# A two-layer graph kernel: ranks from each tile alone, with the preceding count put into row 0 of its mask

### What is the reference?

```python
# layer 0
h = relu(layernorm(x))
deg = sum(adj, axis=1)
x = x + concat([h, adj @ h / (deg + 1)]) @ W.T
# layer 1
h = relu(layernorm(x))
support = h @ weight
mask = (adj != 0)
rank = cumsum(mask, axis=1)
deg = rank[:, -1:]
k = minimum(deg, 100)
pos = rank - (deg - k)
w = mask * where(pos > 0, 0.5 ** (k - pos), 0)
x = x + w @ support + bias
```

### What does the change do?

Each rank now starts afresh in PSUM: one product with `here`, and none with the previous mask. Row 0 of the mask is replaced by the count of neighbours in the tiles that went before (`here` has -1 there). These counts are column sums over all tiles so far (`totals`, one pair of matmuls a tile, for a whole group in one PSUM bank); ScalarE copies them to SBUF in bf16 and two small DMAs on its queue put 4 rows into partition 0 of the mask. The ranks of the nodes in row 0 themselves are made by VectorE for a whole strip (`first_rows`) from a copy of these rows of `adj` (`rows_t`), and enter in the second phase as two more matmuls a strip.

Around it: masks and code buffers are rings of 3 (before 2 and 4), VectorE makes masks two groups ahead, groups are loaded in two halves of 1 MB, codes are stored from the sync queue, the row sums of 5 opening groups (before 2) are made on TensorE, the direct groups are chosen by group and not by blocks of 4 (53 in place of 48; 75 in place of 80 are stored), the direct products of a tile follow those of the next tile's rank, `h` needs no copy (`h_strip`) for the end of a strip, node order is reversed on the host, and loops are unrolled.

```diff
+RING = 3
+HALVES = 2
-PE_SUMS = 2
+PE_SUMS = 5
+DIRECT_GROUPS = (0, 2, 4, 6, 8, 10, 11, 12)
...
 # TensorE
-            def rank(s, b, g, k, first, start):
...
-                    if not start:
-                        prev = mask_at(g, k - 1) if k else mask_at(g + 1, GROUP - 1)
-                        for rows in halves:
-                            nc.tensor.matmul(rank_ps[c][rows, :], carry[:, rows], prev[:, cols], start=False, stop=True,
-                                             skip_group_check=True)
-                    for rows in halves:
-                        ins = nc.tensor.matmul(rank_ps[c][rows, :], here[:, rows], mask_at(g, k)[:, cols], start=start,
-                                               stop=True, skip_group_check=True)
-                    ins.then_inc(rank_done, 1)
+            def totals(n):
+
+                pe.wait_ge(mask_ready, n + 1)
+                if n:
+                    pe.wait_ge(before_ready, n)
+                for k in range(GROUP):
+                    tau = n % groups * GROUP + k
+                    for c in range(2):
+                        ins = nc.tensor.matmul(tot_ps[halves[c], :], later[:, tiles - 1 - tau:2 * tiles - 1 - tau],
+                                               mask[:, n % RING, k, chunks[c]], start=tau == 0, stop=True,
+                                               skip_group_check=True)
+                ins.then_inc(totals_done, 1)
+
+            def rank(n, k, c):
+                step = 2 * (GROUP * n + k) + c
+                if k == 0 and c == 0:
+                    pe.wait_ge(before_in[n % RING], 32 * (n // RING + 1))
+                if step >= 2:
+
+                    pe.wait_ge(relu_done, step - 1)
+                for rows in halves:
+                    ins = nc.tensor.matmul(rank_ps[c][rows, :], here[:, rows], mask[:, n % RING, k, chunks[c]], start=True,
+                                           stop=True, skip_group_check=True)
+                ins.then_inc(rank_done, 1)
...
+            totals(0)
+            waiting = []
+            for n in range(total):
+                s, g = divmod(n, groups)
+                for k in range(GROUP):
+                    rank(n, k, 0)
+                    l0(n, k)
+                    rank(n, k, 1)
+                    if k == 0 and n + 1 < total:
+                        totals(n + 1)
+                    for t in waiting:
+                        direct(t)
+                    waiting = [GROUP * n + k] if is_direct(n) else []
...
 # ScalarE
+            def fetch_before(n):
+
+                act.wait_ge(totals_done, n + 1)
+                if n % groups == 2 and n >= groups:
+
+                    act.wait_ge(rank_v_ready, n // groups)
+                nc.scalar.activation(before[:, n % RING, :], tot_ps[:], ACT.Copy).then_inc(before_ready, 1)
+
+            def put_before(n):
+
+                act.wait_ge(before_ready, n + 1)
                 for c in range(2):
+                    row = F * c + n % groups * GROUP
+                    act.dma_start(mask[0:1, n % RING, :, chunks[c]], before[row:row + GROUP, n % RING, :]
+                                  ).then_inc(before_in[n % RING], 16)
...
+                    relu(n, k, 0)
+                    if k == 1 and n + 1 < total:
+                        put_before(n + 1)
+                    relu(n, k, 1)
+                    if k == 0 and n + 1 < total:
+                        fetch_before(n + 1)
...
 # VectorE
+            def masks(n):
+                if n >= total:
+                    return
+                dve.wait_ge(adj_in[n % SLOTS], 16 * HALVES * (n // SLOTS + 1))
+                if n >= RING:
+
+                    dve.wait_ge(rank_done, 2 * GROUP * (n - RING + 1))
+                nc.vector.tensor_scalar(mask[:, n % RING].rearrange("p k i -> p (k i)"), adj[:, n % SLOTS, :], 0.0, None,
                                         ALU.not_equal).then_inc(mask_ready, 1)
...
+            def first_rows(e):
+
+                dve.wait_ge(adj_v_in, 16 * (e + 1))
+                dve.wait_ge(before_ready, (e + 1) * groups)
+                if e:
+                    dve.wait_ge(w_v_ready, e)
+                nc.vector.tensor_scalar(rank_v[:], adj_v[:], 0.0, MAX_NEIGH + 1.0, ALU.not_equal, ALU.mult
+                                        ).then_inc(dve_step, 1)
+                dve.wait_ge(dve_step, base(e) + 2)
+                nc.vector.tensor_tensor(rank_v[:], rank_v[:], before[:, ((e + 1) * groups - 1) % RING, :], ALU.subtract
+                                        ).then_inc(rank_v_ready, 1)
...
+            for n in range(6, total):
+                s, g = divmod(n, groups)
+                masks(n + 2)
+                if s and g in end_at:
+                    end_at[g](s - 1)
+                row_sums(n + 1)
+                if s and g == 3:
+                    residue(s - 1)
+                if n == groups - 2:
+                    scale_weight(setup_done - 6)
+                if g == groups - 2:
+                    fold(s)
+                if g == groups - 1:
+                    first_rows(s)
```

More of the change, by code:

```diff
@@ L49, with build_program @@
 UNSCALE = 2.0 ** (127 - MAX_NEIGH) / SUPPORT_SCALE
-PE_SUMS = 2
+PE_SUMS = 5
 SQUARES_FROM = 2
+SUPPORTS_AT = 10
 DVE_SHARE = 2560
-def build_program(nc, x_t, adj_t, w_t, weight, bias, out_t):
+DIRECT_GROUPS = (0, 2, 4, 6, 8, 10, 11, 12)
+def build_program(nc, x_t, adj_t, rows_t, w_t, weight, bias, out_t):
     strips, groups = adj_t.shape[0], adj_t.shape[1]
     tiles = groups * GROUP
[L59 to L96, removed]
@@ new lines, in build_program @@
+    total = strips * groups
+    assert tiles == strips * TILES == F and strips == len(DIRECT_GROUPS)
+    edges = [tiles * e // 64 for e in (0, 8, 16, 32, 48, 64)]
+    pieces = [(edges[q], edges[q + 1]) for q in range(5)]
+    first_direct = [groups - d for d in DIRECT_GROUPS]
+    stored_before = [sum(first_direct[:s]) for s in range(strips + 1)]
+    direct_before = [GROUP * sum(DIRECT_GROUPS[:s]) for s in range(strips + 1)]
+    stored_total = stored_before[strips]
+    direct_total = direct_before[strips]
@@ new lines, in is_direct, with stored_index, direct_index, own @@
+    def is_direct(n):
+        return n % groups >= first_direct[n // groups]
+    def stored_index(n):
+        return stored_before[n // groups] + n % groups
+    def direct_index(t):
+        s, k = divmod(t, tiles)
+        return direct_before[s] + k - GROUP * first_direct[s]
+    def own(s):
+        return slice(tiles - TILES * (s + 1), tiles - TILES * s)
+    def place(tau):
+        t = tau % TILES
+        return tau - t + t % (TILES // 2) * 2 + t // (TILES // 2)
+    codes = nc.dram_tensor("codes", (stored_total, P, GROUP * STRIP), U8, kind="Internal").ap()
@@ L224, in temporaries @@
             return [room[:, q * count * F:(q + 1) * count * F].rearrange("p (t f) -> p t f", f=F) for q in range(2)]
+        code_groups = [(s, g) for s in range(strips) for g in reversed(range(first_direct[s]))]
+        code_start = [stored_before[s] for s in range(strips)]
         block = ctx.enter_context(nc.Block())
@@ L275, in load_codes @@
[L275 to L307, removed]
+                sp.dma_start(bias_col[rows, :], bias.unsqueeze(1)).then_inc(par_in, 16)
@@ new lines, in store, with first_supports @@
+            def store(n):
+                m = stored_index(n)
+                sp.wait_ge(relu_done, 2 * GROUP * (n + 1))
+                sp.dma_start(codes[m], code[:, m % RING].rearrange("p k i -> p (k i)")).then_inc(code_out[m % RING], 16)
+            def first_supports(e):
+                sp.wait_ge(lo_done, e + 1)
+                for half in range(2):
+                    row = own(e).start + half * (TILES // 2)
+                    rows = support[0:1, own(e), :].rearrange("p (t half) f -> p half t f", half=2)[:, half]
+                    for c in range(2):
+                        sp.dma_start(support_v[F * c + row:F * c + row + TILES // 2, c, :], rows).then_inc(support_v_in, 16)
@@ new lines, in _ @@
+            for n in range(SLOTS, total):
+                old = n - SLOTS
+                sp.wait_ge(mask_ready, old + 1)
+                if old >= PE_SUMS:
+                    sp.wait_ge(deg_added, old + 1 - PE_SUMS)
+                for half in range(HALVES):
+                    sp.wait_ge(l0_done, HALVES * old + half + 1)
+                    load(n, half)
+                if not is_direct(old):
+                    store(old)
+                s = n // groups
+                if s and n % groups == SUPPORTS_AT:
+                    first_supports(s - 1)
+                if n % groups == groups // 2:
+                    if s:
+                        sp.wait_ge(rank_v_ready, s)
+                    sp.dma_start(adj_v[:], rows_t[s]).then_inc(adj_v_in, 16)
@@ new lines, in _ @@
+            for n in range(total - SLOTS, total):
+                if not is_direct(n):
+                    store(n)
+            for q in range(RING):
```

(164 more changed lines are left out.)

642 lines of the change are left out of this document (246 added, 396 removed).

### What did one profiled run look like?

The page is one execution under the profiler, slowest core; times in us unless marked ns, Lnnn a source line. Parts: engine busy times, 40 slices in busy tenths (PEclk is TensorE's granted clock), DMA queues, the critical chain, the costliest instruction groups (busy, mean ns, idle before and its releaser), DMA issues.

```text
span 1238.5 us, 22027 instructions
## 1 busy us (share of the span) xinstructions
PE 1204.3 (97%) x8146; PEld 551.3 (45%) x8146; DVE 1072.4 (87%) x577; ACT 703.3 (57%) x1174; POOL 17.2 (1%) x31
## 2 busy tenths in 40 slices
PE   3989999999999999999999999999999999999998
PEld 1534454445444544454444444444445444544443
DVE  5799989998998899889878997798778977898886
ACT  1655646665665566556555555455455555568885
POOL 2000000000000000000000000000000000000000
PEclk9999999999999999999999999999999999999999
DMA  8769978998896789768776896676667776368885
GB/s 343 272 261 408 374 271 339 375 376 319 337 375 259 288 340 382 285 261 340 295 255 244 324 341 239 246 280 264 248 235 272 273 256 231 110 224 309 291 308 175
DMA packets 44751, 359.94 MB, mean 291 GB/s; under 512 B 5568, under 2 KB 5568, under 8 KB 28288
## 3 DMA queue, kind: packets, MB, share of 16 engines
q1 hardware_dynamic: 32592, 314.98, 66.7%
q10 hardware_dynamic: 11520, 41.95, 10.9%
q0 software_dynamic: 560, 1.84, 0.4%
HBM read 312.61 MB, written 44.04 MB: 288 GB/s over the span
## 4 chain that ended last, share of the span: by engine, by line
PE 92%; DVE 4%; issue 2%; POOL 1%; DMA 1%; ACT 0%; ACTq 0%; SPq 0%; POOLq 0%; DVEq 0%
PE l L402 34%; PE rank_a L376 9%; PE rank_a L379 9%; PE rank_b L379 8%; PE rank_b L376 8%; PE part L500 7%; PE part L552 6%; PE rank_a L552 2%; PE rank_b L552 2%; PE tr L418 1%; PE sup L450 1%; DVE mask L855 1%; DVE deg_acc L867 1%; PE tr L426 1%; PE tr L478 1%
## 5 line engine op out<-in xcount | busy, mean ns | idle before, releaser
L402 PE MATMUL l<-adj,h_all 128*64 128x512 f32 x2048 | 528.6, 595 | 1.2 <-ACT neigh_t L627 1.2
L867 DVE TENSOR_TENSOR deg_acc<-deg_acc,adj 128x4096 f32<-128x4096 f32 x118 | 521.5, 4419 | 0.0
L855 DVE TENSOR_SCALAR mask<-adj 128x4096 bf16<-128x4096 f32 x128 | 293.3, 2291 | 87.3 <-PE rank_b L379 84.4
L602 ACT ACTIVATE code<-rank_a 128x512 uint8<-128x512 f32 x320 | 191.2, 597 | 277.2 <-PE rank_a L379 270.7
L613 ACT ACTIVATE w_direct<-rank_a 128x512 int16<-128x512 f32 x192 | 114.6, 597 | 203.3 <-PE rank_a L379 203.3
L379 PE MATMUL rank_a<-mask,here 128*64 128x512 bf16 x1024 | 197.9, 381 | 20.3 <-POOLq L349 20.3
L376 PE MATMUL rank_a<-mask,carry 128*64 128x512 bf16 x1008 | 195.4, 383 | 6.7 <-DVE mask L855 6.0
L379 PE MATMUL rank_b<-mask,here 128*64 128x512 bf16 x1024 | 197.5, 381 | 0.0
L376 PE MATMUL rank_b<-mask,carry 128*64 128x512 bf16 x1008 | 194.4, 381 | 0.0
L602 ACT ACTIVATE code<-rank_b 128x512 uint8<-128x512 f32 x320 | 189.8, 593 | 0.6 <-PE rank_b L379 0.5
L402 PEld LDWEIGHTS l<-adj,h_all 128*64 128x64 f32 x2048 | 145.9, 138 | 96.4 <-issue 9.4
(11 more groups left out here) (103 smaller groups left out, 527.3 us busy)
## 6 DMA issues: line engine op xcount, KB each, us to landing
adj<-adj_t SPq DMA_DIRECT2D x128, 2048.0 KB, 8.7
codes<-code ACTq DMA_DIRECT2D x80, 512.0 KB, 6.3
adj<-codes SPq DMA_DIRECT2D x80, 512.0 KB, 4.6
h_strip<-h_all SPq DMA_DIRECT2D x8, 256.0 KB, 5.5
x_all<-x_t SPq DMA_DIRECT2D x3, 512.0 KB, 14.8
out_t<-t_a POOLq DMA_DIRECT2D x4, 256.0 KB, 5.3
out_t<-t_c POOLq DMA_DIRECT2D x3, 256.0 KB, 5.2
x_all<-x_t SPq DMA_DIRECT2D x2, 256.0 KB, 3.7
```

The lines of the kernel that those rows point to most:

```text
L402: ins = nc.tensor.matmul(l0_ps[F * c:F * c + F, :], h_all[:, tiles - 1 - (b * BLOCK_TILES + g * GROUP + k), :], adj[:, g, cols], start=sta ...
L602: nc.scalar.activation(code[:, g, k, c * CHUNK:(c + 1) * CHUNK], rank_ps[c][:], ACT.Relu).then_inc(relu_done, 1)
L855: nc.vector.tensor_scalar(mask[:, g % 2].rearrange("p k i -> p (k i)"), adj[:, g, :], 0.0, None, ALU.not_equal).then_inc(mask_ready, 1)
L867: nc.vector.tensor_tensor(deg_acc[:], deg_acc[:], adj[:, g, :], ALU.add).then_inc(deg_added, 1)
```

### How long did it take before?

| | |
|---|---|
| median of 3 runs | 1238.39 us (1237.39 to 1239.67) |
| profiled execution | 1240.22 us, span 1238.5 us |
| granted TensorE clock, mean | 0.995 of full speed |
| TensorE (PE) busy | 1204.3 us, 97% |
| VectorE (DVE) busy | 1072.4 us, 87% |
| ScalarE (ACT) busy | 703.3 us, 57% |
| HBM read, written | 312.61 MB, 44.04 MB |
| DMA, mean over the span | 291 GB/s |

### Did it help?

The edit cost 8.5% of the run time.

The changed kernel takes 1343.98 us (median of 4 runs, 1335.86 to 1347.33) against 1239.03 us beside it: a ratio of 1.0846, 95% interval 1.0816 to 1.0877. It is 105 us slower, where 1148 us was forecast. The profiled execution spans 1340.1 us.

A forecast was written before the change was run, and what follows sets the result against it. TensorE bounded the sweep before; after, VectorE was to bound the first five strips and TensorE the last three. Some 85 us from the sweep and about 5 us from the second phase gave 1148 us, range 1118 to 1190 us.

The forecast's parts named there:

- Dropping two rank pairs and adding one pair of sums: TensorE, each tile of the sweep: one pair less, 0.22 us a tile, 110 us over 512 tiles.
- the 7.8 and 6.0 us of the forecast: TensorE's time a group after the change: direct from 8.6 to 7.8 us, stored from 6.9 to 6.0 us.
- The second phase: After the sweep: 5 groups of 1.73 us fewer and 16 matmuls more, saving about 5 us.
- the overlap of the chain: Each group's column sums, copy and small DMA: about 3.5 us left from issue to next first rank in a stored group.
- a landing of 6 us: Small DMA of counts: would stall TensorE some 2 us in each of 128 groups; held unlikely in full.
- the strongest way to the other side: Counts reaching row 0 late each group, with a lower clock: about 1290 us; a part may cost 10 to 30 us.
- all ways to a slower kernel: Whole kernel slower by over 0.2%: chance 0.05, against 0.93 for faster and 0.02 for within 0.2%.
- leave more room: Sweep: the longer VectorE-bound groups give the counts more time to land, so a full stall is unlikely.
- The price named for it: Whole kernel if a landing took 6 us and the clock dropped: about 1290 us.
- the gain itself: Sweep: some 85 us given back, at 117 to 120 us a strip on VectorE against 105 to 123 on TensorE.
- the first five strips: Early sweep: become bound by VectorE, 6.71 us a group, and shrink by 6 to 8%.
- the last three: Late strips of the sweep: stay bound by TensorE and shrink by about 10%.

### Why was the prediction wrong?

The main cause of the outcome is a closed loop that the change puts into every group: the first rank of a group, the column sums of the next, ScalarE's copy, two small DMAs into row 0 of the mask, the first rank of the next group. Where it binds, it takes about 8.7 us a group whatever else the group does. With the counts sent to a spare place and nothing waiting for them, the kernel took 1213.6 us in place of 1344.0; before the change it took 1239.0. With all computed, ScalarE's issues as they were and the sums made up to two groups ahead, it took 1252.9 us. So the wait for the counts costs more than the whole loss of 105 us, and all the rest of the change together is a gain of 25 us.

**What was right.** Dropping two rank pairs and adding one pair of sums takes 0.22 us from a tile: direct tiles went from 2.15 to 1.72 us, and the sums of a group, 0.87 us, are paid after its first tile. Without the wait, direct groups took 7.7 us and stored ones 6.3 us, about the 7.8 and 6.0 us of the forecast. The second phase, from the last rank on, fell from 164.0 to 162.4 us, where about 5 us were forecast.

**The step that failed** is the overlap of the chain. The forecast had about 3.5 us of a stored group left between the issue of the small DMAs and the next first rank, held a landing of 6 us for unlikely in full, and put the wait for the counts at nothing in its sum. It named this as the strongest way to the other side, at 1290 us, but gave all ways to a slower kernel 5 chances in 100. The wait was real in most groups: a rank waited for the counts in 96 of the 128. The copy starts 2.4 us after the first rank and the DMAs go out 0.6 us later; 3.0 us of a stored group's 6.0 us are left, or 3.7 us of the 6.7 us at which VectorE would have paced it, and about 5.5 us were needed. So the longer groups that were to "leave more room" did not leave enough. A stored group grew to 8.9 us, past the 6.9 us that it took before.

The price named for it was 54 us too low as well, and does not follow from its own terms: a stall of 2 us in each of 128 groups is 256 us on top of 1148 us, and not the 142 us that lead to 1290 us. How that sum was made is not on record. Measured against the forecast's 6.0 and 7.8 us, a stored group came 2.9 us longer and a direct one 0.7 us.

What the rows could have told: the smallest transfers whose landing the page before shows, 256 KB, took 5.5 us in the sweep, at a DMA share of 0.78 over the span, and 3.7 us at the start. Smaller ones, of 16 KB, stand in the trace before, at its start: 7.1 and 7.7 us. Single landings in the sweep took as little as 2.5 us, but the medians of its transfers (5.5 us for 256 KB, 6.3 us for 512 KB, 8.7 us for 2 MB) are all above 3.5 us. Nothing there is as small as 4 KB, so they do not settle it, but the chance of a wait should have been far higher.

**Why the small DMAs are slow.** They are 4 KB each, and on a quiet queue their packets start 1.24 us after the issue and end at 1.43 us. With the loads cut to a quarter of their bytes and all issues kept, the second one's first packet came at 1.75 us and not at 3.28 us, and the whole kernel at 1234.4 us. In the two kernels that issued their loads otherwise (in one piece, or with the first half held back) the delay grows with the bytes that the sync queue has issued and not yet moved: 1.2 us for 100 KB, 4.7 us for 1.9 MB. It is less than moving all these bytes takes, and in the changed kernel the count fits loosely (3.9 us at 1.3 MB, 3.5 us at 1.9 MB), so by what rule the engines choose is not shown. Which of the two small DMAs suffers is set by the order of issue, but neither order that was tried sets both free: a group's 2.1 MB of `adj` and a stored group's 0.5 MB of codes have to pass in any case. In one piece in place of halves the kernel took 1311.7 us, with the first half held back until the counts had landed 1362.9 us. No run sent the counts by a third queue or the loads in smaller pieces.

The Trainium skill (DMA: Bandwidth & Descriptors, "Queues, rings and completion order") says that a DMA engine takes turns between the queues it has work for, packet by packet, and that a packet is typically some 9 to 17 descriptors. Whether the trace agrees is open, since its records do not show where such a packet ends. If each 8 KB record were one (309 ns in the median), it would not agree, as 53 small DMAs issued within 0.5 us after a half load started 3.8 us after their issue in the median. If the 8 records that a half load leaves to each of 16 engines are one packet, it would: the longest delay between 200 and 1000 us was 4.29 us, 3.05 us beyond the quiet 1.24 us, and the 1.05 MB of a half load take an estimated 3.8 us at the 274 GB/s of that stretch. The same page ("Issuing engines are not separate DMA queues") says that DMAs from all engines run on the same 16 DMA engines, and with that the trace agrees: with fewer bytes on the sync queue alone, the small DMAs of ScalarE's queue went from 3.28 to 1.75 us.

**The other term that was mis-sized** is the gain itself. Some 85 us were forecast for the sweep, by comparing TensorE and VectorE over a whole strip: the first five strips were to be bound by VectorE, the last three by TensorE. Even without any wait for the counts the sweep fell only from 1054 to 1027 us, 27 us. A strip is not one stretch: in its first five groups VectorE carries the end of the strip before, and these groups took 46.4 us for 44.0 us in a strip near the middle, with TensorE idle for 5.4 us. Only the 11 later groups gained, 82.5 us for 89.5 us. Over all eight strips the openings took 382 us for 361 us and the later groups 646 us for 694 us. So the border between the two engines runs inside a strip and not between strips: from the third strip on TensorE was never idle in the later groups, and was idle for 5 us in every opening. Its longest single wait there, 3.4 us, was for the last step of the layernorm on VectorE, which stood behind a row sum and a mask (4.42 and 2.28 us). That VectorE could have used its slack in the later groups for this, if masks were made more than two groups ahead, is a guess that no run tried.

**The clock** was named as a second-order risk and is one: it was granted at 0.93 in the window from 140 to 280 us (0.99 in the like window before), where TensorE had begun to idle in most groups, and 0.984 over the span (0.995 before). It does not explain the loss: the kernel without the wait was granted 0.987 and took 1213.6 us. At 301 us, after TensorE had idled for 2.47 us, the layer 0 products of a tile took 1.89 us and not 1.02 us, nearly double, as at the lower of its two levels (1.2 and not 2.4 GHz).

**The later start** of 9 us is the same chain, once: the first group's sums took 1.9 us, then the copy 0.6 us, and 6.9 us passed from the issue of its DMAs to the first rank. Without the wait the first rank came at 22.0 us.

**What stays open:** what the 1.2 us of DMA issue a group on ScalarE costs by itself, what the kernel with the sums two groups ahead still loses in its later groups, and by what rule a small DMA waits for bulk on the other queue.

### What carries over to other kernels?

When work is taken off the bounding engine and a round trip (engine, copy, small DMA, engine) is put in its place, write down that round trip as a loop with its own length, and compare it with the group's length; if it is the longer, it sets the time and the saved products are worth nothing. Take the landing of a small DMA from rows under the same DMA load, and count the bytes queued ahead of it, not its own. Start such a chain earlier: about half a group more before its result is needed (1.3 groups in place of 0.9) returned 91 of the 105 us here.

### What did the runs show of the hardware?

- A DMA of 4 KB from SBUF to SBUF on one queue was held up by the bulk on another: 1.24 us from its issue to its first packet when little was outstanding, 3.8 us behind a half load of 1 MB, 4.7 us with 1.9 MB outstanding. A half load issued 0.22 us after it held it up too (3.34 us).
- Its issue took 0.58 us of ScalarE's queue, so the two DMAs take nearly 1.2 us a group in which ScalarE starts nothing new. With HBM as the destination the issue took 0.25 us.
- The same matrix products took 1.89 us and 1.02 us in one kernel, the longer time just after TensorE had idled for 2.47 us.
